# Six SBUF-to-SBUF operations of a scan stage on GpSimd instead of VectorE

## The chip, the cores and the metric

The program runs on one core of a Trainium2 chip. The core has TensorE (PE, matrix products into PSUM), VectorE (DVE), ScalarE (ACT), GpSimd (POOL) and SyncE (SP, which here only issues DMAs). They run side by side and wait for one another by semaphores that the program sets by hand. GpSimd reads and writes SBUF, not PSUM. The metric is the device time of one execution in microseconds; the median of the runs is compared.

## The reference, cut to what matters

An audio tower over 16 sequences of 249 patches with 128 channels: patch embedding, then a residual block with a selective scan of two layers, then a residual block with a mixture of 8 experts of which each token takes 2.

```python
h = tokens(x) @ W.T + pos
y = layernorm(h)
for i in range(2):
    dt = softplus(y @ Wdt[i] + bdt[i])            # 128 channels
    Bm, Cm = y @ WB[i] + bB[i], y @ WC[i] + bC[i] # 16 states
    a = exp(dt[..., None] * A[i])
    b = (dt * y)[..., None] * Bm[:, :, None, :]
    s = linear_scan(a, b)                         # s[t] = a[t] s[t-1] + b[t]
    y = relu(einsum('bldn,bln->bld', s, Cm) + D_skip[i] * y) @ Wlin[i] + blin[i]
h = h + y @ Wdec + bdec
h = h + moe(layernorm(h))                         # top 2 of 8 experts, softmax gates
```

## The kernel before, in words

Activations lie with channels on the 128 partitions and tokens along the free axis. A tile is two sequences, 498 tokens; there are 8 tiles. The scan stage has 16 slots, one for each tile and layer, in an order that interleaves two tiles: odd slots (but for the first ones) are layer 0 of a tile, even ones layer 1 of the tile before. `run_slots` gives each engine the same list of slots, and each engine has its own `slot` function, so that the order of the work is written out by hand on every engine. Slots 5 to 12 are run in a hardware loop.

A slot goes over 16 groups (steps) of 8 channels times 16 states = 128 rows. In step i, TensorE spreads dt and dx of the group over the partitions with a 0/1 matrix (L1263, L1267, into PSUM), ScalarE makes `decay = exp(dt * A)` (L611), VectorE multiplies spread dx by B in PSUM (L890, one step ahead of the scan) and scans (L911, into one of 4 `state` buffers), GpSimd multiplies the state by C (L416, into one of 8 `hc` buffers), and TensorE sums over states (L1179, every four steps). Before the scan of step i, VectorE waits until GpSimd has done the product of step i - 4.

Beside this, each slot carries work for other tiles, at steps that `place` gives as a table `at` (name of the operation: step in which each engine does it, behind its own main instruction of that step):

- `project`: dt, B and C of the slot after this one. TensorE projects (L1140, L1144, L1149, all into the PSUM bank PRE), ScalarE makes z, |z|, exp(-|z|), log(1 + .) (L473 to L485), and VectorE makes dt = max(z, 0) + log (`step`, L769) and dx = dt * y (`step_times_y`, L774). ScalarE rounds both to the matmul's short format, dt_hi and dx_hi (L507, L511), and VectorE makes the remainders dt_lo = dt - dt_hi and dx_lo = dx - dx_hi (`low_dt` L781, `low_dx` L788). SyncE copies high and low parts side by side into S_dt and S_dx (`place_split`, L313 to L327), which TensorE needs for step 0 of the next slot.
- `embed`, in most odd slots: the embedding and normalisation of a later tile. VectorE's last step is Y = cen * rstd (`normal`, L762), in step 13; TensorE projects it in step 0 of the following slot, in the middle of its queue.
- `route`: residual, normalisation, router logits, top 2 and seats in the expert queues. In even slots ScalarE makes rrstd, VectorE xn = rcen * rrstd (`route_norm`, L803) in step 3, TensorE makes the logits in step 6 (L1196) and VectorE does a chain of 19 small operations (`route_op`, L814 to L846, 32 elements wide), at most two a step, from step 5 on: "half 0" ones stand before the step's scan, "half 1" ones behind it. In odd slots the chain ends with seats (L850 to L869) in steps 4 to 6. GpSimd scatters tokens to the queues in memory (`scatter`, L405), four in each slot from slot 5 on: steps 7, 9, 11, 13 in odd slots and 0, 2, 4, 6 in even ones.

Slots 0, 1, 2 and 14 have tables of their own, in which the operations lie a few steps later. After the scan stage come the rest of the routing and 70 blocks of 128 tokens through the experts, which this change does not touch.

## Time and profile before

| | |
|---|---|
| Time, median of 3 runs | 856.63 us (856.4 to 858.06) |
| Span of the profiled execution | 853.7 us |
| PE busy | 609.9 us, 71% |
| VectorE busy | 676.6 us, 79% |
| ScalarE busy | 401.8 us, 47% |
| GpSimd busy | 530.5 us, 62% |

The span runs from the first to the last instruction of one execution that the hardware profiler took; the time measured for a run holds it and a little around it. The profiled execution's own time is given by its span only. An engine is busy while one of its instructions is executed; an instruction that has started and waits for an SBUF port counts as busy and reads as a long one. Starts and ends in the timeline are microseconds from the span's start. "idle before <- releaser" is the engine's idle time and the instruction whose end allowed it to go on. Two like instructions in a row are one row, marked x2. Consecutive instructions of one engine overlap in the rows by some hundredths of a microsecond.

### The profile page before, as it was taken

The numbers are of one execution on the slowest core, as the hardware profiler recorded it, in microseconds if no ns is written. First come the engines' busy times: TensorE is split into PE (matmuls) and PEld (weight loads), VectorE is DVE, ScalarE is ACT, GpSimd is POOL, SyncE is SP. The second block draws the span as 40 slices with busy tenths as digits, with TensorE's granted clock in tenths as the row PEclk, the third lists the DMA queues.
The fourth block names the chain that finished last, engine by engine and source line by source line (L and its number), as shares of the span: only waits on it lengthen the run. The fifth ranks groups of instructions, "written<-read, shape, count | busy, mean of one in ns | idle before, by whom it ended". The sixth has DMA issues, their size and how long they took to land. (4 is left out here: it accounts for less than half of the span.)

```text
span 853.7 us, 12759 instructions
## 1 busy us (share of the span) xinstructions
PE 609.9 (71%) x2846; PEld 339.3 (40%) x2846; DVE 676.6 (79%) x1284; ACT 401.8 (47%) x810; POOL 530.5 (62%) x522
## 2 busy tenths in 40 slices
PE   4568778777686877878687777858599779997000
PEld 1133233333233333333333233323289779997000
DVE  1299999899989989998998999799847647775212
ACT  1455465655553555555354554534256446664000
POOL 0067767666775677677567767857765667776220
PEclk9878888988976988797788876869869999999555
DMA  8510221020211202021110202020022222211332
GB/s 261 146 33 16 48 49 29 20 48 1 58 37 27 46 16 58 0 57 33 30 41 19 60 2 57 13 51 7 19 63 64 68 68 67 62 58 37 99 103 86
DMA packets 45750, 43.92 MB, mean 51 GB/s; under 512 B 10799, under 2 KB 43172, under 8 KB 45462
## 3 DMA queue, kind: packets, MB, share of 16 engines
q1 hardware_dynamic: 33542, 32.22, 15.1%
q0 software_dynamic: 8128, 9.31, 3.9%
q10 hardware_dynamic: 4048, 2.04, 0.8%
q8 instruction: 11, 0.18, 0.1%
q14 instruction: 21, 0.17, 0.1%
HBM read 15.90 MB, written 11.75 MB: 32 GB/s over the span
## 5 line engine op out<-in xcount | busy, mean ns | idle before, releaser
L416 POOL TENSOR_TENSOR hc_all<-state,C 128x498 f32<-128x498 f32 x256 | 340.2, 1335 | 198.2 <-DVE state L911 191.3
L911 DVE TENSOR_TENSOR_SCAN state<-decay,psum 128x498 f32<-128x498 f32 x256 | 300.9, 1178 | 0.0
L611 ACT ACTIVATE decay<-psum,acol 128x496 f32<-128x496 f32 x256 | 172.8, 677 | 214.2 <-PE psum L1263 213.2
L1267 PE MATMUL psum<-S_dx,spreadr 128*128 128x498 f32 x256 | 133.5, 521 | 119.6 <-DVE state L911 118.1
L890 DVE TENSOR_TENSOR psum<-psum,B 128x498 f32<-128x498 f32 x256 | 170.2, 667 | 30.1 <-PE psum L1267 29.8
L1263 PE MATMUL psum<-S_dt,spreadr 128*128 128x498 f32 x256 | 169.9, 664 | 7.6 <-DMA S_dx<-dx_lo 7.6
L1267 PEld LDWEIGHTS psum<-S_dx,spreadr 128*128 128x128 f32 x256 | 58.2, 227 | 200.9 <-DVE state L911 189.1
L1263 PEld LDWEIGHTS psum<-S_dt,spreadr 128*128 128x128 f32 x256 | 57.6, 225 | 108.2 <-issue 70.9
L436 POOL DMA_INDIRECT results<-hT,goes_now x70 | 70.5, 1008 | 44.3 <-issue 21.5
L405 POOL DMA_INDIRECT queue<-staged,seats x64 | 83.9, 1310 | 19.0 <-issue 11.8
L1345 PE MATMUL psum<-hc_all 128*128 128x128 f32 x560 | 78.6, 285 | 11.7 <-DVE hc_all L1025 11.3
L1179 PE MATMUL psum<-hc_all,gath 128*32 128x498 f32 x512 | 85.2, 747 | 0.2
L1336 PE MATMUL psum<-hT,hc_all 128*128 128x128 f32 x560 | 78.8, 286 | 0.0
L1345 PEld LDWEIGHTS psum<-hc_all 128*128 128x128 f32 x560 | 70.4, 197 | 15.4 <-issue 14.0
L1336 PEld LDWEIGHTS psum<-hT,hc_all 128*128 128x128 f32 x560 | 71.5, 200 | 1.1 <-issue 1.0
L695 ACT COPY hc_all<-moe_all 128x516 f32 x70 | 43.6, 622 | 53.5 <-DVE hc_all L1025 52.1
L1102 DVE SCALAR_TENSOR_TENSOR moe_all<-moe_all,gates,htok 125x128 f32<-125x128 f32 x24 | 6.8, 347 | 48.8 <-DMA moe_all<-results 48.8
L685 ACT ACTIVATE hc_all<-psum,hc_all 128x128 f32<-128x128 f32 x140 | 44.2, 371 | 0.7 <-PE psum L1336 0.7
L1025 DVE TENSOR_SCALAR hc_all<-psum,hc_all 128x128 f32<-128x128 f32 x140 | 42.2, 343 | 1.0 <-PE psum L1336 1.0
L1016 DVE COPY hc_all<-moe_all 128x640 f32 x70 | 35.4, 506 | 1.9 <-issue 1.1
L1033 DVE TENSOR_TENSOR hT<-psum,hc_all 128x128 f32<-128x128 f32 x70 | 20.0, 285 | 20.0 <-DMA results<-hT,goes_now 17.5
L1020 DVE COPY goes<-xg 128x1 int32 (+1 forms) x70 | 10.8, 154 | 29.9 <-issue 29.7
(155 smaller groups left out, 732.0 us busy)
## 6 DMA issues: line engine op xcount, KB each, us to landing
xg<-queue SPq DMA_DIRECT2D x70, 64.5 KB, 1.8
moe_all<-results SPq DMA_DIRECT2D x16, 250.0 KB
S_dt<-dt_hi SPq DMA_DIRECT2D x32, 124.5 KB, 2.3
S_dx<-dx_hi SPq DMA_DIRECT2D x32, 124.5 KB, 2.4
S_dt<-dt_lo SPq DMA_DIRECT2D x32, 124.5 KB, 2.3
S_dx<-dx_lo SPq DMA_DIRECT2D x32, 124.5 KB, 2.3
moe_all<-w_down SPq DMA_DIRECT2D x1, 2560.0 KB, 13.6
moe_all<-w_up SPq DMA_DIRECT2D x1, 2064.0 KB, 8.9
```

The costliest lines, as they stand in the source:

```text
L405: nc.gpsimd.indirect_dma_start(out=queue, out_offset=bass.IndirectOffsetOnAxis(ap=seats[0:n, j, k:k + 1], axis=0), in_=staged[0:n, j, k, : ...
L416: nc.gpsimd.tensor_tensor(hc[i % 8][:], state[i % 4][:], C[par][:], ALU.mult).then_inc(hc_done, 1)
L436: nc.gpsimd.indirect_dma_start(out=results, out_offset=bass.IndirectOffsetOnAxis(ap=goes_now[b][:], axis=0), in_=ysb[b][:], in_offset=None ...
L611: nc.scalar.activation(decay[i % 4][:, :, 1:LENGTH], bank(DT + i % 2).rearrange("p (b t) -> p b t", b=PER_TILE)[:, :, 1:LENGTH], ACT.Exp, ...
L685: ins = nc.scalar.activation(hid[b][:, f, :], up_out(b, f), ACT.Relu, bias=up_w[b][:, HIDDEN + f:HIDDEN + f + 1])
L890: nc.vector.tensor_tensor(bank(DX + (i + par) % 3), bank(DX + (i + par) % 3), B[par][:], ALU.mult).then_inc(b_done, 1)
L911: nc.vector.tensor_tensor_scan(state[i % 4][:], decay[i % 4][:].rearrange("p b t -> p (b t)"), bank(DX + (i + par) % 3), 0.0, ALU.mult, AL ...
L1179: ins = nc.tensor.matmul(psum[32 * quad:32 * quad + 32, NSUM * BANK:NSUM * BANK + TOK], gath[:, group(i) % 4, :], hc[i % 8][:], start=Fals ...
L1263: nc.tensor.matmul(bank(DT + i % 2), spreadr[:, g % 8, :], S_dt[par][:, g // 8, :], start=True, stop=True).then_inc(rep_dt, 1)
L1267: nc.tensor.matmul(bank(DX + (i + par) % 3), spreadr[:, g % 8, :], S_dx[par][:, g // 8, :], start=True, stop=True).then_inc(rep_dx, 1)
L1336: ins = nc.tensor.matmul(up_out(b, f), up_w[b][:, 128 * f:128 * (f + 1)], xT[b][:], start=True, stop=True)
L1345: ins = nc.tensor.matmul(bank(4 + b, 128), hid[b][:, f, :], down_w[b][:, 128 * f:128 * (f + 1)], start=(f == 0), stop=(f == FCH - 1))
```

## The change

The six operations leave VectorE's `slot` and go into GpSimd's, each behind the state product of its step and ahead of the scatter: Y (`normal`), dt (`step`), dx (`step_times_y`), dt_lo, dx_lo and xn (`route_norm`). For the first tile, before slot 0, they stay on VectorE (`first_normal`, `first_step`). Since ScalarE now writes z with Relu, dt is a plain sum of two tensors; |z| is taken from the projection in PSUM and not from z, and TensorE's projection of B, which overwrites that bank, waits for it. The low and high parts are three or so steps later. The chain of small routing operations stays on VectorE.

```diff
             def project(o):
                 return dict(wdt=o, z=o + 1, abs=o + 2, wb=o + 3, exp=o + 3, b=o + 3, ln=o + 4, dt=o + 4, wc=o + 5, c=o + 5,
-                            dx=o + 5, dt_hi=o + 6, dt_lo=o + 6, dx_hi=o + 7, dx_lo=o + 7)
+                            dx=o + 5, dt_hi=o + 9, dt_lo=o + 8, dx_hi=o + 10, dx_lo=o + 10)
...
             if second or before_last:
...
-                          c=8, dx=7, dt_hi=9, dt_lo=8, dx_hi=10, dx_lo=9,
+                          c=8, dx=7, dt_hi=11, dt_lo=10, dx_hi=12, dx_lo=12,
...
+            def normal(t, h):
+                pool.wait_ge(rstd_done, t + 1)
+                pool.wait_ge(diag_done, h + 1)
+                nc.gpsimd.tensor_tensor(Y[0][:], cen[:], rstd[:], ALU.mult).then_inc(y0_done, 1)
+
+            def step(x):
+                pool.wait_ge(zlog_done, x + 1)
+                pool.wait_ge(z_done, x + 1)
+                pool.wait_ge(dtlo_done, x)
+                nc.gpsimd.tensor_tensor(dt[:], zpre[:], zexp[:], ALU.add).then_inc(dt_done, 1)
+
+            def step_times_y(x, layer):
+                pool.wait_ge(dt_done, x + 1)
+                nc.gpsimd.tensor_tensor(dx[:], dt[:], Y[layer][:], ALU.mult).then_inc(dx_done, 1)
+
+            def low_dt(x):
+                pool.wait_ge(hi_done, 2 * x + 1)
+                for half in s_in:
+                    pool.wait_ge(half, 64 * x)
+                nc.gpsimd.tensor_tensor(dt_lo[:], dt[:], dt_hi[:].bitcast(f32), ALU.subtract).then_inc(dtlo_done, 1)
+
+            def low_dx(x):
+                pool.wait_ge(hi_done, 2 * x + 2)
+                nc.gpsimd.tensor_tensor(dx_lo[:], dx[:], dx_hi[:].bitcast(f32), ALU.subtract).then_inc(dxlo_done, 1)
+
+            def route_norm(t):
+                pool.wait_ge(r_rstd, t + 1)
+                if not early(t, 1):
+                    pool.wait_ge(r_trx, t)
+                nc.gpsimd.tensor_tensor(xn[:, 0:TOK], rcen[:], rrstd[:], ALU.mult).then_inc(r_xn, 1)
...
                     nc.gpsimd.tensor_tensor(hc[i % 8][:], state[i % 4][:], C[par][:], ALU.mult).then_inc(hc_done, 1)
+                    if embed is not None and i == at["normal"]:
+                        normal(embed, h)
+                    if project:
+                        x, l, _ = project
+                        if i == at["dt"]:
+                            step(x)
+                        if i == at["dx"]:
+                            step_times_y(x, l)
+                        if i == at["dt_lo"]:
+                            low_dt(x)
+                        if i == at["dx_lo"]:
+                            low_dx(x)
+                    if route[1] is not None and i == at["r_xn"]:
+                        route_norm(route[1])
                     if route[2] is not None and i in at["scatters"]:
                         scatter(route[2], scatter_half(h, layer), at["scatters"].index(i))
...
-                nc.scalar.activation(zpre[:], bank(PRE), ACT.Identity, bias=bdt(layer)).then_inc(z_done, 1)
-
-            def z_abs(x):
-                act.wait_ge(z_done, x + 1)
-                nc.scalar.activation(zexp[:], zpre[:], ACT.Abs).then_inc(abs_done, 1)
+                nc.scalar.activation(zpre[:], bank(PRE), ACT.Relu, bias=bdt(layer)).then_inc(z_done, 1)
+
+            def z_abs(x, layer):
+                nc.scalar.activation(zexp[:], bank(PRE), ACT.Abs, bias=bdt(layer)).then_inc(abs_done, 1)
...
                                                  bank(DX + (i + par) % 3), 0.0, ALU.mult, ALU.add).then_inc(scan_done, 1)
-                    if embed is not None and i == at["normal"]:
-                        normal(embed, h)
-                    if project:
-                        x, l, _ = project
-                        if i == at["dt"]:
-                            step(x)
...
                     if route[1] is not None:
-                        if i == at["r_xn"]:
-                            route_norm(route[1])
                         chain(at["r_chain"], route[1], i, 1)
...
             def project_b(x, layer):
-                pe.wait_ge(z_done, x + 1)
+                pe.wait_ge(abs_done, x + 1)
```

## Rows read from the trace of the kernel before

**Rows 1.** Span, and each engine's busy time, share and instructions, from the page.

```profile
span 853.7 us, 12759 instructions
...
PE 609.9 (71%) x2846; PEld 339.3 (40%) x2846; DVE 676.6 (79%) x1284; ACT 401.8 (47%) x810; POOL 530.5 (62%) x522
```

**Rows 2.** Slots 1, 7, 8, 13: stretch, length, VectorE busy in scans (count), clock, DMA.

```profile
73.50:103.80 30.30, 18.93 (x16) 0.94 0.15 34
...
277.90:315.10 37.20, 18.71 (x16) 0.87 0.15 34
315.10:352.80 37.70, 18.85 (x16) 0.77 0.15 34
...
502.80:539.40 36.60, 18.73 (x16) 0.73 0.16 36
```

**Rows 3.** Groups of VectorE by shape: count, busy us, mean ns, idle before.

```profile
L890 DVE TENSOR_TENSOR psum<-psum,B 128x498 f32<-128x498 f32 x256 | 170.2, 667 | 30.1 <-PE psum L1267 29.8
...
L762 DVE TENSOR_TENSOR Y<-cen,rstd 128x498 f32<-128x498 f32 x8 | 17.0, 2126 | 8.0 <-ACT rstd L533 8.0
L769 DVE SCALAR_TENSOR_TENSOR dt<-zpre,zexp 128x498 f32<-128x498 f32 x16 | 12.4, 776 | 5.7 <-ACT zexp L485 5.7
L774 DVE TENSOR_TENSOR dx<-dt,Y 128x498 f32<-128x498 f32 x16 | 10.4, 651 | 0.0
```

**Rows 4.** Groups of GpSimd by shape: the state product.

```profile
L416 POOL TENSOR_TENSOR hc_all<-state,C 128x498 f32<-128x498 f32 x256 | 340.2, 1335 | 198.2 <-DVE state L911 191.3 <-PE psum L1179 3.6 <-issue 2.3
```

**Rows 5.** Timeline of VectorE and GpSimd, end of slot 7: start, duration, instruction.

```profile
304.82 1.18 DVE L911 TENSOR_TENSOR_SCAN state<-decay,psum 128x498 f32<-128x498 f32 x1
305.27 1.23 POOL L405 DMA_INDIRECT queue<-staged,seats  x1 [0.19 <-issue]
305.92 3.58 DVE L762 TENSOR_TENSOR Y<-cen,rstd 128x498 f32<-128x498 f32 x1
...
306.53 2.43 POOL L416 TENSOR_TENSOR hc_all<-state,C 128x498 f32<-128x498 f32 x2
...
309.15 1.66 POOL L405 DMA_INDIRECT queue<-staged,seats  x1 [0.20 <-issue]
```

**Rows 6.** The same timeline behind Y, TensorE and VectorE.

```profile
311.82 1.86 PE L1140 MATMUL psum<-Y,wdt 128*128 128x498 f32 x2
...
314.55 0.69 DVE L890 TENSOR_TENSOR psum<-psum,B 128x498 f32<-128x498 f32 x1 [1.71 <-PE psum L1267]
...
317.50 0.68 DVE L890 TENSOR_TENSOR psum<-psum,B 128x498 f32<-128x498 f32 x1 [1.17 <-PE psum L1267]
```

**Rows 7.** Timeline of slot 8: xn, the logits, and the chain's L818.

```profile
322.52 0.65 DVE L803 TENSOR_TENSOR xn<-rcen,rrstd 128x498 f32<-128x498 f32 x1
...
323.08 0.68 DVE L890 TENSOR_TENSOR psum<-psum,B 128x498 f32<-128x498 f32 x1
323.22 0.95 PEld L1196 LDWEIGHTS psum<-wr,xn 128*125 128x125 f32 x8 [0.39 <-DVE xn L803]
...
329.70 1.58 POOL L416 TENSOR_TENSOR hc_all<-state,C 128x498 f32<-128x498 f32 x1 [0.40 <-DVE state L911]
...
330.12 1.22 DVE L818 TENSOR_TENSOR prob<-prob,small_k 125x32 f32<-125x32 f32 x1
```

**Rows 8.** Timeline of the last slot, seats part of the chain, without projection on VectorE.

```profile
585.25 0.17 DVE L854 TENSOR_TENSOR pick<-hot,seat 125x32 f32<-125x32 f32 x1
...
588.03 0.71 DVE L869 TENSOR_SCALAR plc<-plc 125x8 f32<-125x8 f32 x1
```

**Rows 9.** Timeline of the last slot, xn between two products of GpSimd.

```profile
602.31 2.94 POOL L416 TENSOR_TENSOR hc_all<-state,C 128x498 f32<-128x498 f32 x2
603.38 0.77 DVE L803 TENSOR_TENSOR xn<-rcen,rrstd 128x498 f32<-128x498 f32 x1
```

**Rows 10.** DMA issues: KB each, median us from issue to landing.

```profile
S_dx<-dx_lo SPq DMA_DIRECT2D x32, 124.5 KB, 2.3
```

More of the change, by code:

```diff
@@ L593, in _ @@
             squared(1)
+            z_abs(0, 0)
             b_rows(0, 0, 0)
-            z_abs(0)
             z_exp(0)
@@ L652, in slot @@
                             z_rows(x, l)
+                        if i == at["abs"]:
+                            z_abs(x, l)
                         if i == at["b"]:
                             b_rows(x, 1 - par, l)
-                        if i == at["abs"]:
-                            z_abs(x)
                         if i == at["exp"]:
@@ L756, in _, with first_normal, first_step @@
                                           narrow[:, l, :].unsqueeze(2).to_broadcast([128, STATES, GCH])).then_inc(consts, 1)
-            def normal(t, h):
-                dve.wait_ge(rstd_done, t + 1)
-                if h is not None:
-                    dve.wait_ge(diag_done, h + 1)
+            def first_normal():
+                dve.wait_ge(rstd_done, 1)
                 nc.vector.tensor_tensor(Y[0][:], cen[:], rstd[:], ALU.mult).then_inc(y0_done, 1)
-            def step(x):
-                dve.wait_ge(zlog_done, x + 1)
-                if not early(x, 1):
-                    dve.wait_ge(dtlo_done, x)
-                nc.vector.scalar_tensor_tensor(out=dt[:], in0=zpre[:], scalar=0.0, in1=zexp[:], op0=ALU.max,
-                                               op1=ALU.add).then_inc(dt_done, 1)
-            def step_times_y(x, layer):
-                dve.wait_ge(dt_done, x + 1)
-                nc.vector.tensor_tensor(dx[:], dt[:], Y[layer][:], ALU.mult).then_inc(dx_done, 1)
-            def low_dt(x):
-                dve.wait_ge(hi_done, 2 * x + 1)
-                if not early(x, 1):
-                    for half in s_in:
-                        dve.wait_ge(half, 64 * x)
-                nc.vector.tensor_tensor(dt_lo[:], dt[:], dt_hi[:].bitcast(f32), ALU.subtract).then_inc(dtlo_done, 1)
-            def low_dx(x):
-                dve.wait_ge(hi_done, 2 * x + 2)
-                if not early(x, 1):
-                    for half in s_in:
-                        dve.wait_ge(half, 64 * x)
+            def first_step():
+                dve.wait_ge(zlog_done, 1)
+                nc.vector.tensor_tensor(dt[:], zpre[:], zexp[:], ALU.add).then_inc(dt_done, 1)
+                dve.wait_ge(dt_done, 1)
+                nc.vector.tensor_tensor(dx[:], dt[:], Y[0][:], ALU.mult).then_inc(dx_done, 1)
+                dve.wait_ge(hi_done, 1)
+                nc.vector.tensor_tensor(dt_lo[:], dt[:], dt_hi[:].bitcast(f32), ALU.subtract).then_inc(dtlo_done, 1)
+                dve.wait_ge(hi_done, 2)
                 nc.vector.tensor_tensor(dx_lo[:], dx[:], dx_hi[:].bitcast(f32), ALU.subtract).then_inc(dxlo_done, 1)
@@ L876, in _ @@
             STEPS = 18
-            normal(0, None)
-            step(0)
-            step_times_y(0, 0)
-            low_dt(0)
-            low_dx(0)
+            first_normal()
+            first_step()
             def slot(h, layer, after, project, embed, route=(None,) * 4):
@@ L912, in slot @@
                                                  bank(DX + (i + par) % 3), 0.0, ALU.mult, ALU.add).then_inc(scan_done, 1)
-                    if embed is not None and i == at["normal"]:
-                        normal(embed, h)
-                    if project:
-                        x, l, _ = project
-                        if i == at["dt"]:
-                            step(x)
-                        if i == at["dx"]:
-                            step_times_y(x, l)
-                        if i == at["dt_lo"]:
-                            low_dt(x)
-                        if i == at["dx_lo"]:
-                            low_dx(x)
                     if route[1] is not None:
-                        if i == at["r_xn"]:
-                            route_norm(route[1])
                         chain(at["r_chain"], route[1], i, 1)
```

## The prediction, made before the changed kernel ran

> **What bounds the kernel now.** I read the engine shares first. VectorE is busy 79% of the span and GpSimd 62% [rows 1]. Then I cut the scan stage into its 16 slots, one for each 16 scans. The stage runs from 43.0 to 605.3 us, which is 562.3 us. A slot lasts 30.3 us while nothing is routed, about 37.2 us in an odd slot (layer 0, with embedding) and about 37.7 us in an even one (layer 1, with routing) [rows 2]. Next I read the costs on VectorE. A step of a slot is one multiply (667 ns) [rows 3] and one scan (1.18 us) [rows 5]. Consecutive VectorE instructions overlap by some 0.08 us: the scan at 304.82 is followed at 305.92, 1.10 us later [rows 5]. So a step is 0.58 + 1.10 = 1.68 us, and 16 steps are 27 us. What a slot lasts beyond 27 us is side work on VectorE and waiting.
>
> The diff moves some of that side work. The moved instructions take 0.65 us when nothing holds them (dx; both low parts read alike) [rows 3], 0.56 to 0.57 us of VectorE from start to start: normalisation for the router starts at 322.52 and the multiply behind it at 323.08 [rows 7]. Y is the exception: mean 2126 ns [rows 3], because in the steady odd slots it takes about 3.6 us. The timeline shows why [rows 5]. VectorE asks at 306.0 when the scan ends. GpSimd is in a scatter until 306.50, then runs two state-times-C products without a break until 308.96, and only then is Y computed, until 309.50. The next scatter, started in the gap at 309.15, is itself stretched to 1.66 us. **This is the row that decides the case:** a VectorE instruction with two SBUF inputs waits not for one GpSimd instruction but for the end of GpSimd's unbroken run. Afterwards TensorE takes 1.86 us for the two passes of the next projection, and VectorE idles 1.71 us and, a step later, 1.17 more [rows 6].
>
> **What would go from VectorE.** Dt, dx and two low parts in each of 15 projecting slots: 60 x 0.57 = 34 us, about 36 with what stretched dt now and then (its mean is 776 ns, not 650 [rows 3]). Router normalisation in seven slots: 4. Y in seven: three undisturbed at 0.57 and four at about 3.5, 16 us. The idle behind the four: 11. Together 67 us. That is the gain if GpSimd could take it all unseen.
>
> **What it costs GpSimd.** The state-times-C product has the same form, two 128x498 inputs in SBUF and one output [rows 4], and back to back two of them take 2.43 us [rows 5], so I price each moved instruction at 1.22. Bounds: 1.0 us if a form without the state read is quicker, 1.6 if it is held as the product at 329.70 is [rows 7]; I take 1.22, the row of the same shape. A scatter is 1.23 us plus 0.19 of gap and 0.03 [rows 5]. A steady slot has 16 products (19.5), four scatters (5.8) and now five moved instructions (6.1): 31.4 us, 62.8 for a pair. VectorE's pair without the moved work would be 2 x 27 plus 6.5 and 2.8 of routing chain, 63.3. So both are full, and what counts is where each waits. VectorE may run at most four states ahead (the scan waits for the product four before).
>
> **Odd slot, walked from its first scan at 0.** Scans at 1.68 apiece. After scan 4 (ends 7.9) comes the chain's fill and pick. Without dt ahead of it pick beats the product to the port, as it does in the last slot, 0.17 us [rows 8], where it took 1.17 before. The cast after scan 5 wins likewise. The tensor_scalar on plc before scan 6 does not: in the last slot it was stretched to 0.71 by one product [rows 8], and here product 5 and dx stand in an unbroken run, so it waits about 1.8. Scan 6 starts at 12.8. From product 7 at 15.8 GpSimd has, up to Y, seven products, three scatters, two low parts, Y itself and 0.37 us of a small extra instruction: 16.7 us. Y is done at 32.5 (before: 31.6, from the slot's start at 277.9 [rows 2] to the end at 309.50 [rows 5]). TensorE meets the projection in step 0 of the next slot and stands there. From the start of that projection to the next multiply were 2.73 us (311.82 to 314.55) [rows 6], so the multiply is at 35.2 and the next slot's first scan at 35.8 instead of 37.15. An odd slot saves 1.35, not the 8.6 that left VectorE: Y's path has only changed engines. Four such slots: -5.4. Odd slot 13 has no Y and is 36.6 now [rows 2]; it saves its 2.3 of moved work, 1 of pick and cast and some of the wait, -4.5.
>
> **Even slot, from its first scan at 0.** Product 0, scatter, products 1 and 2, scatter, product 3 (8.55 to 9.8), xn until 11.0. Before, xn was done at 8.0 and TensorE loaded it for the logits at once [rows 7]: it waits for xn. Now it stands 3 us, logits until 12.1, next spread until 13.3, and scan 6 starts at 14.0. In that time GpSimd runs product 4, dt, scatter, product 5, dx. Scan 6 ends at 15.2. The chain's third instruction (L818) comes there: dx is to follow product 5, then product 6, with no gap until 18.5. L818 runs at 18.6 and is done at 18.7. Before it took 1.22 behind one product and was done at 331.34, which is 16.2 after the slot's start [rows 2, 7]: +2.5. The rest of the chain asks on every half step. L825 before scan 9 finds product 8 as today and the low dt behind it (+1.2); L835 after scan 11, which finds GpSimd idle today, finds the rest of the low dx and product 11 (+1.9); 0.57 for dx_lo goes, and small shifts of the other waits bring 0.2: +2.7. **Even slot: +5.2**, in slots 6, 8, 10 and 12: +20.8. Slot 4 has no scatters, +3. Slot 14 has its dt two steps later, with the same chain and scatters: +3.5.
>
> **The rest.** Slots 0 to 2: moved work -2.85, -2.85 and -2.3, with GpSimd at 25 of 27 us. But dx_lo moves from step 9 to 12, ends there at 23.9 and its copy lands 2.3 later [rows 10], at 26.2; TensorE needs it to spread for a multiply due at 26.3. I charge +0.9 each: -5.3. Slot 3: moved work out, Y 2.0 later in an idle that exists now: -2.5. Last slot: xn behind product 14, done about 3.0 later than 604.15 [rows 9], in front of the logits that the whole routing tail waits for; L818 no longer waits 1.2 there and 0.7 leaves the slot: +1. ScalarE loses nothing: its abs now reads PSUM, and the B projection waits for it, up to 1.3 us of TensorE in even slots, inside the stall for xn (without that cover +0.4 a slot). Its high parts come three steps later and find dt done. SP's copies follow in the same order. The first tile stays on VectorE.
>
> Sum: -5.4 - 4.5 + 20.8 + 3 + 3.5 - 5.3 - 2.5 + 1 = +10.6 us. The span of the profiled execution is 853.7 us [rows 1], 2.9 below the median of 856.6, so it is an ordinary one and I add the sum to the median: **867**.
>
> The Trainium skill, page "SBUF — State Buffer", section "Who interferes with whom", has the shared pair of ports held for a whole instruction, the other engine blocked until that one ends. By that wording VectorE would get in after one product. The trace has it otherwise wherever GpSimd's next instruction was ready at the handover [rows 5], and agrees only where it was not: in the last slot VectorE slipped between two products, 0.77 us against a second product stretched (the two took 2.94) [rows 9]. The first rival is what that wording would give.
>
> **Rivals.** (1) The port passes on after each GpSimd instruction; faster. One mechanism: L818, L825 and L835 then wait 2.4, 1.2 and 1.2 less in five even slots (-24), in slot 4 3 x 1.2 (-3.6), plc's tensor_scalar 1.2 less in five odd ones (-6). 867 - 34 = 833. For it: rows 9. Against: Y in five slots and a dt in slot 14 waited through. It decides as soon as a third of its 34 us comes true: then the change is no loss. (2) TensorE's stalls feed back; slower still. It stands about 4 us for Y and 3 for xn a pair; the projection behind a stall took 1.86 us for its two passes [rows 6], the granted clock over the slot behind such a stall is 0.77 against 0.94 in slot 1 [rows 2], and if the steps after each stall run so, ten steady slots lose another 1.5: 882. For it: those rows; against: the spread has a step of slack. (3) VectorE is all that counts, the gain of 67 arrives: 790. Against: GpSimd's 62.8 a pair. (4) Gains and holdups cancel: the L818 stall falls into a scatter's gap (five times 2.4 off), 855 to 858.
>
> **How the numbers follow.** Forecast 0.50; rival 1 0.19; rival 2 0.12; rival 3 0.05; rival 4 0.14. Predicted 867. The price of a GpSimd instruction (1.0 to 1.6) moves the sum by -8 to +14 and Y's path with it. The range goes from just above rival 1 to rival 2 and a bit: 836 to 884, leaving out rival 3, half of rival 1's spread and the end of rival 2. Half of the chance of the forecast's own spread lies in 861 to 874. Within 0.2% (1.7 us, about what a measurement of this kernel tells from no change): 0.08. Faster 0.30 (rivals 1 and 3, a part of 4), slower 0.62.
>
> **What would show it.** In the new profile L818 should last 3 us and more in even slots, and L835 about 2; if both stay near 1.2 and 0.2, rival 1 holds. GpSimd should be busy some 610 us, VectorE below 640. TensorE's idle should be put down to GpSimd's Y and xn, 3 to 5 us each a pair. Odd slots should measure 35 to 36.5, even ones 42 to 43.5; slots 0 to 2 28 to 29. The prediction is wrong if even slots come out under 38, or if moved instructions take other than 1.2 to 1.6 us.

## The result, and the profile after

The changed kernel takes 866.98 us (median of 4 runs, 863.58 to 868.33) against 856.51 for the kernel before on the same chip (4 runs, 856.08 to 858.06): a ratio of 1.0122, 95% interval 1.0099 to 1.0145. It is slower by 10.5 us, and 867 was predicted. The profiled execution has a span of 866.5 us. In this document ratios leave out an execution that is over 1.5% above the fastest of its kernel; there is one, of four_dx7 (830.71 us). The total came out, but several terms of its sum did not, and they cancelled. The rest of this document takes the sum apart.

The page of the changed kernel, span and busy times, which answers to [rows 1]:

```profile
span 866.5 us, 12748 instructions
...
PE 602.9 (70%) x2846; PEld 337.4 (39%) x2846; DVE 632.4 (73%) x1210; ACT 402.4 (46%) x810; POOL 591.7 (68%) x596
```

VectorE has lost 44 us of busy time and GpSimd has gained 61, and the program is longer. Neither engine is full. The time is in waits between them.

The moved operations on GpSimd, by shape (count, busy us, mean ns, idle before):

```profile
L417 POOL TENSOR_TENSOR dt<-zpre,zexp 128x498 f32<-128x498 f32 x15 | 18.9, 1258 | 0.0
L431 POOL TENSOR_TENSOR dx_lo<-dx,dx_hi 128x498 fp32r<-128x498 f32 x15 | 18.7, 1246 | 0.0
L437 POOL TENSOR_TENSOR xn<-rcen,rrstd 128x498 f32<-128x498 f32 x7 | 8.6, 1233 | 0.0
L411 POOL TENSOR_TENSOR Y<-cen,rstd 128x498 f32<-128x498 f32 x7 | 8.6, 1232 | 0.0
```

They cost about what was assumed: 1.22 us, where two starts in a row are 1.19 to 1.22 apart (340.66 to 341.85 in slot 8 below). A row is some 0.04 longer, as rows overlap. Next, the groups that wait longer than they did, the first two answering to [rows 3] and [rows 7]:

```profile
L910 DVE TENSOR_TENSOR psum<-psum,B 128x498 f32<-128x498 f32 x256 | 169.9, 666 | 73.2 <-PE psum L1273 72.9
L841 DVE TENSOR_TENSOR prob<-prob,small_k 125x32 f32<-125x32 f32 x8 | 14.5, 1816 | 0.1
L1269 PE MATMUL psum<-S_dt,spreadr 128*128 128x498 f32 x256 | 171.0, 668 | 44.5 <-DMA S_dx<-dx_lo 44.2
L1146 PE MATMUL psum<-Y,wdt 128*128 128x498 f32 x32 | 27.4, 954 | 17.4 <-POOL Y L411 15.8 <-DVE Y L804 0.9 <-issue 0.4
L1202 PE MATMUL psum<-wr,xn 128*125 128x8 f32 x64 | 10.9, 298 | 18.6 <-POOL xn L437 18.2 <-DVE xn L826 0.4
```

VectorE's multiply (L910, before L890) waits 73.2 us for TensorE's spread, 30.1 before. TensorE in its turn waits for a copy of the low part (44 us, 8 before), for Y (16, 3 before) and for xn (18, 4 before). L841 is the chain's instruction that was L818 before.

The slots, cut from first scan to first scan as in [rows 2], in us. "Start" is the first scan of slot 0. "end" is the end of the last scan. The other kernels are the experiments below.

| | start | 0 | 1 | 2 | 3 | 4 | 5 | 6 | 7 | 8 | 9 | 10 | 11 | 12 | 13 | 14 | 15 | end |
|---|---|---|---|---|---|---|---|---|---|---|---|---|---|---|---|---|---|---|
| before | 43.0 | 30.5 | 30.4 | 30.6 | 31.6 | 37.0 | 37.3 | 37.5 | 37.2 | 37.7 | 37.1 | 37.8 | 37.1 | 37.9 | 36.6 | 37.9 | 27.9 | 605.3 |
| after | 45.8 | 35.7 | 31.4 | 32.7 | 29.6 | 34.5 | 37.1 | 41.2 | 37.0 | 39.7 | 36.0 | 41.1 | 35.8 | 40.3 | 34.3 | 37.0 | 27.9 | 616.9 |
| y_back | 46.2 | 32.9 | 31.2 | 32.6 | 29.6 | 34.5 | 34.7 | 40.6 | 33.5 | 40.1 | 33.6 | 40.1 | 33.3 | 40.4 | 32.8 | 37.9 | 27.4 | 601.5 |
| xn_back | 44.8 | 35.7 | 31.7 | 31.7 | 29.6 | 35.1 | 36.2 | 39.5 | 37.0 | 38.7 | 35.7 | 39.0 | 35.7 | 39.2 | 33.7 | 37.4 | 28.0 | 608.5 |
| proj_back | 45.0 | 33.6 | 31.8 | 29.8 | 31.2 | 38.3 | 35.8 | 41.1 | 36.6 | 39.9 | 35.7 | 41.3 | 36.6 | 39.9 | 32.9 | 38.9 | 27.2 | 615.7 |
| start_fix | 43.2 | 29.2 | 28.8 | 28.8 | 29.4 | 34.5 | 37.1 | 41.1 | 37.0 | 39.6 | 34.8 | 40.0 | 34.8 | 40.1 | 32.8 | 37.4 | 28.5 | 597.1 |
| four_only | 44.0 | 30.1 | 32.3 | 29.0 | 29.6 | 34.4 | 34.3 | 38.0 | 33.4 | 37.8 | 33.3 | 35.7 | 33.6 | 39.7 | 32.1 | 37.4 | 28.7 | 583.4 |
| four_dx7 | 42.2 | 28.5 | 30.8 | 28.9 | 29.7 | 35.1 | 32.5 | 35.7 | 33.6 | 37.7 | 33.6 | 37.9 | 33.5 | 35.8 | 33.2 | 37.5 | 28.6 | 574.6 |
| four_chain7 | 42.5 | 30.1 | 31.2 | 29.4 | 30.1 | 33.8 | 32.5 | 36.5 | 32.4 | 36.2 | 33.6 | 36.1 | 32.4 | 36.1 | 31.9 | 40.2 | 28.1 | 572.7 |

Slot 0 alone is 5.2 us longer, and the prologue 2.8: two places where the prediction had a gain or nothing. The timeline of the changed kernel in the first microseconds of slot 0 (start, duration, instruction, idle before):

```profile
45.76 1.18 DVE L931 TENSOR_TENSOR_SCAN state<-decay,psum 128x498 f32<-128x498 f32 x1
46.86 0.66 DVE L910 TENSOR_TENSOR psum<-psum,B 128x498 f32<-128x498 f32 x1
47.10 1.23 POOL L447 TENSOR_TENSOR hc_all<-state,C 128x498 f32<-128x498 f32 x1 [44.20 <-DVE state L931]
...
48.30 1.22 POOL L411 TENSOR_TENSOR Y<-cen,rstd 128x498 f32<-128x498 f32 x1
...
49.57 2.03 PE L1146 MATMUL psum<-Y,wdt 128*128 128x498 f32 x2 [3.99 <-POOL Y L411]
52.47 0.69 DVE L910 TENSOR_TENSOR psum<-psum,B 128x498 f32<-128x498 f32 x1 [3.86 <-PE psum L1273]
```

In the first slot Y of the next tile is due at step 0, and TensorE wants it at once. On GpSimd it comes behind product 0, which comes behind scan 0. TensorE stands 3.99 us with everything behind the projection in its queue, and VectorE stands 3.86 us for that.

Just ahead of slot 1's first scan (81.47), same view:

```profile
76.69 0.78 PE L1269 MATMUL psum<-S_dt,spreadr 128*128 128x498 f32 x1 [4.22 <-DMA S_dx<-dx_lo]
...
78.00 0.68 DVE L910 TENSOR_TENSOR psum<-psum,B 128x498 f32<-128x498 f32 x1 [1.95 <-PE psum L1273]
...
80.87 0.68 DVE L910 TENSOR_TENSOR psum<-psum,B 128x498 f32<-128x498 f32 x1 [2.19 <-PE psum L1273]
```

The copy of the low part lands late, and VectorE loses 1.95 and 2.19 us, where 0.9 was charged.

Slot 8, the steps in which the router's xn and the chain stand, answering to [rows 7]:

```profile
334.36 1.23 POOL L437 TENSOR_TENSOR xn<-rcen,rrstd 128x498 f32<-128x498 f32 x1
...
335.64 1.04 PE L1202 MATMUL psum<-wr,xn 128*125 128x8 f32 x8 [2.52 <-POOL xn L437]
...
337.27 0.69 DVE L910 TENSOR_TENSOR psum<-psum,B 128x498 f32<-128x498 f32 x1 [0.36 <-PE psum L1273]
...
338.20 1.22 POOL L405 DMA_INDIRECT queue<-staged,seats  x1 [0.19 <-issue]
339.06 4.08 DVE L841 TENSOR_TENSOR prob<-prob,small_k 125x32 f32<-125x32 f32 x1
339.46 1.25 POOL L447 TENSOR_TENSOR hc_all<-state,C 128x498 f32<-128x498 f32 x1
340.66 1.23 POOL L421 TENSOR_TENSOR dx<-dt,Y 128x498 f32<-128x498 f32 x1
341.85 1.23 POOL L447 TENSOR_TENSOR hc_all<-state,C 128x498 f32<-128x498 f32 x1
343.06 0.67 DVE L910 TENSOR_TENSOR psum<-psum,B 128x498 f32<-128x498 f32 x1
```

L841 works on 32 elements and lasts 4.08 us. It has to let a scatter, a product, dx and another product pass before it runs. The prediction put this wait at 3.4 us.

### The profile page after: what moved, and what is told of

Its sections match the earlier page's. It is cut to its first block and busy times, and to the rows that moved or that the text cites. A ratio compares the mean times of both kernels' runs of the same rounds, so it can differ in the third digit from the quotient of the medians.

```text
span 866.5 us, 12748 instructions
## 1 busy us (share of the span) xinstructions
PE 602.9 (70%) x2846; PEld 337.4 (39%) x2846; DVE 632.4 (73%) x1210; ACT 402.4 (46%) x810; POOL 591.7 (68%) x596
## 5 line engine op out<-in xcount | busy, mean ns | idle before, releaser
L447 POOL TENSOR_TENSOR hc_all<-state,C 128x498 f32<-128x498 f32 x256 | 318.0, 1249 | 148.1 <-DVE state L931 138.8
L910 DVE TENSOR_TENSOR psum<-psum,B 128x498 f32<-128x498 f32 x256 | 169.9, 666 | 73.2 <-PE psum L1273 72.9
L1273 PE MATMUL psum<-S_dx,spreadr 128*128 128x498 f32 x256 | 125.1, 489 | 65.3 <-DVE state L931 64.0
L405 POOL DMA_INDIRECT queue<-staged,seats x64 | 82.1, 1282 | 19.6 <-issue 12.4
L1351 PE MATMUL psum<-hc_all 128*128 128x128 f32 x560 | 78.8, 285 | 10.9 <-DVE hc_all L1031 10.6
L1031 DVE TENSOR_SCALAR hc_all<-psum,hc_all 128x128 f32<-128x128 f32 x140 | 42.2, 343 | 1.1 <-PE psum L1342 1.0
L1146 PE MATMUL psum<-Y,wdt 128*128 128x498 f32 x32 | 27.4, 954 | 17.4 <-POOL Y L411 15.8
```

Source lines behind the costliest of these rows:

```text
L405: nc.gpsimd.indirect_dma_start(out=queue, out_offset=bass.IndirectOffsetOnAxis(ap=seats[0:n, j, k:k + 1], axis=0), in_=staged[0:n, j, k, : ...
L447: nc.gpsimd.tensor_tensor(hc[i % 8][:], state[i % 4][:], C[par][:], ALU.mult).then_inc(hc_done, 1)
L910: nc.vector.tensor_tensor(bank(DX + (i + par) % 3), bank(DX + (i + par) % 3), B[par][:], ALU.mult).then_inc(b_done, 1)
L1273: nc.tensor.matmul(bank(DX + (i + par) % 3), spreadr[:, g % 8, :], S_dx[par][:, g // 8, :], start=True, stop=True).then_inc(rep_dx, 1)
L1351: ins = nc.tensor.matmul(bank(4 + b, 128), hid[b][:, f, :], down_w[b][:, 128 * f:128 * (f + 1)], start=(f == 0), stop=(f == FCH - 1))
```

## The experiments

Each kernel was timed against the kernel before on one chip, but not all on the same chip. Differences between two experiments are differences of medians; by the ratios to the kernel before they shift by up to about 1 us. "VectorE" and "GpSimd" say which engine runs an operation.

### y_back: Y alone back on VectorE

```diff
-                    if embed is not None and i == at["normal"]:      # GpSimd's slot
-                        normal(embed, h)
+                    if embed is not None and i == at["normal"]:      # VectorE's slot, behind the scan
+                        normal(embed, h)
```

> The changed kernel with Y (normalisation for the scan) back on VectorE; the other five stay on GpSimd. Theory (Y's path only changed engines): VectorE asks for the port at the end of scan 13 and waits until GpSimd's unbroken run ends, so Y is done about where it is now; the three undisturbed slots get their early Y back, slot 0's 4 us among them; in all 860 to 866, odd slots 36 to 38. Rival (moving Y is what costs the change its gain): 15 us or more come back, under 852.

Measured: 854.53 us (849.55 to 857.2), ratio 0.9973, interval 0.9952 to 0.9994. Neither number is hit; the rival is nearer. Y on GpSimd costs about 12 us. The table shows where: the five odd slots 5 to 13 sum to 180.2 us after and 167.9 here, and slot 0 gives 2.8, while the even ones 4 to 14 stay (233.8 and 233.7). The timeline of this kernel at the end of slot 7:

```profile
307.36 1.24 POOL L431 TENSOR_TENSOR dx_lo<-dx,dx_hi 128x498 fp32r<-128x498 f32 x1
308.04 2.30 DVE L817 TENSOR_TENSOR Y<-cen,rstd 128x498 f32<-128x498 f32 x1
308.55 1.24 POOL L447 TENSOR_TENSOR hc_all<-state,C 128x498 f32<-128x498 f32 x1
309.98 1.45 POOL L405 DMA_INDIRECT queue<-staged,seats  x1 [0.19 <-issue]
```

Y is still held through GpSimd's run until the gap ahead of the scatter, but for 1.65 us, not for the 2.9 of [rows 5], because the run in front of it is now shorter. In the changed kernel Y stands behind the same products in GpSimd's own queue, and is 1.23 us itself instead of 0.65. GpSimd is also further behind: Y ends 27.9 us after slot 7's start here and 33.4 us after it in the changed kernel.

### xn_back: the router's xn alone back on VectorE

```diff
-                    if route[1] is not None and i == at["r_xn"]:     # GpSimd's slot
-                        route_norm(route[1])
+                        if i == at["r_xn"]:                          # VectorE's slot
+                            route_norm(route[1])
```

> The changed kernel with xn (normalisation for the router) back on VectorE. Theory (TensorE stands for a late xn in seven slots): the wait of TensorE for xn, 2.5 us in an even slot, goes, VectorE pays 0.57; 859 to 863. Rival (what bounds the even slot is the chain's wait for the port): L841 asks earlier and waits that much longer for the same backlog, even slots stay at 40 to 41, 866 to 868.

Measured: 860.29 us (856.9 to 863.56), ratio 1.0037, interval 1.0014 to 1.0061. The theory's number holds: xn on GpSimd costs 6.7 us, most of it in the even slots (41.2, 39.7, 41.1, 40.3 become 39.5, 38.7, 39.0, 39.2). The chain's instruction (L839 here) waits 4.05 us in each of them, more than with xn on GpSimd. So the rival is there in part: some of what xn gives back goes into a longer wait of the chain (L818 of the kernel before).

### proj_back: dt, dx and both low parts back on VectorE, only Y and xn on GpSimd

```diff
-                            dx=o + 5, dt_hi=o + 9, dt_lo=o + 8, dx_hi=o + 10, dx_lo=o + 10)
+                            dx=o + 5, dt_hi=o + 6, dt_lo=o + 6, dx_hi=o + 7, dx_lo=o + 7)
...
-                          c=8, dx=7, dt_hi=11, dt_lo=10, dx_hi=12, dx_lo=12,
+                          c=8, dx=7, dt_hi=9, dt_lo=8, dx_hi=10, dx_lo=9,
...
+            def step(x):                                             # VectorE; likewise dx and the low parts
+                dve.wait_ge(zlog_done, x + 1)
+                dve.wait_ge(z_done, x + 1)
+                dve.wait_ge(dtlo_done, x)
+                nc.vector.tensor_tensor(dt[:], zpre[:], zexp[:], ALU.add).then_inc(dt_done, 1)
```

> Dt, dx and both low parts back on VectorE in their old steps; only Y and xn on GpSimd, dt as the new plain sum, z as in the changed kernel. Theory (GpSimd's backlog is what makes Y, xn and the chain wait): with four instructions less a slot on GpSimd, L841 lasts 1.2 us again, Y is done sooner than in either kernel, even slots 37 to 38, odd ones 34 to 36, in all 848 to 856. Rival (the gain so far comes from the four, the loss from Y and xn): slower than the changed kernel, 868 to 874.

Measured: 867.25 us (862.8 to 867.76), ratio 1.0115, interval 1.0079 to 1.0152. The theory falls and the rival is nearer. The whole loss of the change is there with the two normalisations (and |z| from PSUM, which this kernel keeps). Moving the four projecting operations, which the prediction blamed for the even slots, neither adds to the total nor takes from it. By slots (table), having them on GpSimd saves 5.6 us in the even ones and costs 2.6 in the odd ones and 3.0 in slots 0 to 3. Without them in GpSimd's queue the chain's instruction (L851 here) waits 1.03 us, as before the change, but now dt on VectorE waits. The timeline of this kernel in slot 8:

```profile
331.61 1.25 POOL L447 TENSOR_TENSOR hc_all<-state,C 128x498 f32<-128x498 f32 x1
332.09 3.69 DVE L810 TENSOR_TENSOR dt<-zpre,zexp 128x498 f32<-128x498 f32 x1
332.80 1.24 POOL L437 TENSOR_TENSOR xn<-rcen,rrstd 128x498 f32<-128x498 f32 x1
333.99 1.24 POOL L447 TENSOR_TENSOR hc_all<-state,C 128x498 f32<-128x498 f32 x1
335.42 1.46 POOL L405 DMA_INDIRECT queue<-staged,seats  x1 [0.19 <-issue]
```

The added xn makes an unbroken run of three, and dt waits 3.04 us through it. In the kernel before, with a run of two, dt of slot 8 took 0.73 us and got in after one product: here a run that is longer by one instruction costs VectorE more than that instruction.

### start_fix: the changed kernel with the first slots mended

Y of slot 0 is back on VectorE, z and |z| of the very first projection (ahead of slot 0) are as before the change, and dt_lo and dx_lo, still on GpSimd, are two to three steps earlier in slots 0 to 2.

```diff
+            if first or h == 2:
+                at.update(dt_lo=8, dt_hi=9, dx_lo=9, dx_hi=10)
+            if second:
+                at.update(dt_lo=8, dt_hi=9, dx_lo=9, dx_hi=10)
...
-                    if embed is not None and i == at["normal"]:
+                    if embed is not None and i == at["normal"] and not early(h, 1):
...
+                    if embed is not None and i == at["normal"] and early(h, 1):      # VectorE
...
-                pe.wait_ge(abs_done, x + 1)
+                pe.wait_ge(z_done if early(x, 1) else abs_done, x + 1)
```

> The changed kernel, three things of its start undone: the first tile's z and abs as in the kernel before (abs from SBUF, B projection not waiting for it), Y of slot 0 on VectorE, low and high parts of slots 0 to 2 two or three steps earlier (still on GpSimd). Theory (the start's losses stand by themselves): first scan back at 43.0, slot 0 down by 4 to 5 us, slots 1 to 3 by about 1.5 each in all 3; 856 to 859. Rival (GpSimd's steady load decides, the start is made up or lost elsewhere): 864 or more.

Measured: 852.94 us (845.91 to 856.87), ratio 0.9949, interval 0.9917 to 0.9982. It gains 14.0 us on the changed kernel, more than was expected. The first scan is at 43.2 again and slots 0 to 3 take 29.2, 28.8, 28.8 and 29.4, 13.2 less than in the changed kernel. The start of slot 0 in this kernel, to be held against the one above:

```profile
44.28 0.65 DVE L829 TENSOR_TENSOR Y<-cen,rstd 128x498 f32<-128x498 f32 x1
...
44.99 1.14 PE L1163 MATMUL psum<-Y,wdt 128*128 128x498 f32 x2 [1.94 <-DVE Y L829]
...
47.00 0.68 DVE L925 TENSOR_TENSOR psum<-psum,B 128x498 f32<-128x498 f32 x1 [0.38 <-PE psum L1290]
```

Five more microseconds came in slots 9 to 13 of the profiled execution (36.0, 41.1, 35.8, 40.3 and 34.3 become 34.8, 40.0, 34.8, 40.1 and 32.8), where nothing was edited. I have no row that explains them; that execution (848.59 us) is also 4.3 below the median of its kernel. Without the mistakes at the start the change is a small gain.

### four_only: the four projecting operations on GpSimd, Y and xn on VectorE, first slots mended

It is start_fix with the edits of y_back and xn_back:

```diff
-                    if embed is not None and i == at["normal"] and not early(h, 1):      # GpSimd
-                        normal(embed, h)
...
-                    if route[1] is not None and i == at["r_xn"]:                         # GpSimd
-                        route_norm(route[1])
...
+                    if embed is not None and i == at["normal"]:                          # VectorE
+                        normal(embed, h)
...
+                        if i == at["r_xn"]:                                              # VectorE
+                            route_norm(route[1])
```

> Only dt, dx and the two low parts on GpSimd; Y and xn on VectorE, and the three things of the start undone as in start_fix. Theory (the four are cheap on GpSimd, Y and xn are what must not queue behind its backlog): the three gains add, slots 29 us early, odd ones 33 to 34, even ones 39: 830 to 836. Rival (the gains overlap, because each only gives its wait to the next): 842 or more.

Measured: 831.98 us (826.84 to 837.1), ratio 0.9717, interval 0.9683 to 0.9752. The theory's number holds. Where it comes from, slot by slot against the kernel before: odd slots 5 to 13 sum to 166.7 instead of 185.3, even ones 4 to 14 to 223.0 instead of 225.8. The gain is nearly all in the odd slots. Slot 1 is 32.3 us and not 29, and there Y waits 2.29 us behind two products. The even ones are unequal, and follow where VectorE is held. In slot 12 (39.7 us) the chain's instruction (L852 here, L818 before) waits 4.06 us; in slots 6 and 8 (38.0 and 37.8) a later one waits 2.3 and another 2.9; in slot 10 (35.7) nothing waits longer than 1.7.

### four_dx7: the same, and dx two steps later in even slots

```diff
+            elif layer == 1 and not before_last and not last:
+                at.update(dx=7)
```

> four_only with dx in step 7 instead of 5 in the even slots before the last, so that behind the scatter of step 4 GpSimd has products 5 and 6 and then a scatter, and not product, dx, product. Theory (the chain's L818 waits for the end of GpSimd's unbroken run): it lasts 1.2 to 2.6 us instead of 2.6 to 4.1, even slots lose about 1.2 us each: 4 to 7 us under four_only. Rival (its length is given by something else, or dx only blocks the next one of the chain): within 2 us of four_only.

Measured: 825.29 us (818.24 to 830.71), ratio 0.9612, interval 0.958 to 0.9644. The chain's instruction (L854 here) waits 2.87 us in slots 8 and 10 (37.7 and 37.9 us long), where the one wait of this kind in four_only was 4.06: one instruction out of the run in front of it, 1.2 us off its wait. In slots 6 and 12 (35.7 and 35.8) nothing waits longer than 1.7. The theory's total holds (6.7 us under four_only), but not its account of it: the chain's instruction was to last 1.2 to 2.6 us. The two profiled executions differ by 8.0 us. Of these 3.4 lie in the even slots, unevenly (2.3 and 3.9 gained in slots 6 and 12, nothing in 8, 2.2 lost in 10), and 5.0 in the prologue and slots 0 and 1, whose code is the same (the granted clock over slot 0 is 0.87 here and 0.61 in four_only). So it is not shown that the gain comes from the edit's own place.

### four_chain7: dt, dx and the low parts later in even slots

```diff
+            elif layer == 1 and not before_last and not last:
+                at.update(dt=7, dx=7, dt_lo=9, dx_lo=11)
```

> Y and xn on VectorE, the first slots' Y as before the change, and the other four operations on GpSimd; in the even slots of the loop dt and dx both stand behind product 7, dt_lo behind 9 and dx_lo behind 11, so that behind product 6 nothing of the four is left in front of L818. Theory (L818 waits because instructions stand ready behind product 6): its wait falls from 2.9 to about 1.2 us, an even slot is 1 us shorter than with dx alone moved, 819 to 823 us. Rival (dt later makes S_dt and S_dx late for the next slot's spread): L818 falls but TensorE waits for the copies at the slot's start, 825 to 832 us.

Measured: 823.21 us (822.09 to 826.23), ratio 0.9605, interval 0.958 to 0.963. It lies 0.2 above the theory's range and below the rival's, and its interval covers that of four_dx7, so the two are not told apart. The wait fell, but to 1.7 to 2.2 us and not to 1.2. Slot 10 shows why:

```profile
380.79 2.44 POOL L453 TENSOR_TENSOR hc_all<-state,C 128x498 f32<-128x498 f32 x2
380.90 2.39 DVE L854 TENSOR_TENSOR prob<-prob,small_k 125x32 f32<-125x32 f32 x1
...
383.44 1.44 POOL L411 DMA_INDIRECT queue<-staged,seats  x1 [0.20 <-issue]
```

Two products stand back to back ahead of the scatter even with none of the moved work between them: GpSimd has fallen behind the scans. The rival is there in part: TensorE's wait for the copies grew from 39.9 us in four_dx7 to 45.2. Slot 14 grew to 40.2 as well, but its table is not edited, and I have no row for that.

### port_probe and port_probe2: the handover of the port by itself

Both compute nothing of the reference and write zeros. GpSimd runs up to four products of 128x498 in a row, and VectorE asks for one multiply with two SBUF inputs while the first is running, in port_probe behind a copy in PSUM, in port_probe2 behind a scan that reads PSUM, as in the kernel.

```diff
                 dve.wait_ge(go, n + 1)
-                nc.vector.tensor_copy(psum[:, 512:512 + N], psum[:, 0:N]).then_inc(filled, 1)
-                nc.vector.tensor_tensor(x[:, 0:size], a[:, 0:size], b[:, 0:size], ALU.mult).then_inc(probed, 1)
+                nc.vector.tensor_tensor_scan(y[:], e[:], psum[:, 0:N], 0.0, ALU.mult, ALU.add).then_inc(filled, 1)
+                nc.vector.tensor_tensor(x[:, 0:32], a[:, 0:32], b[:, 0:32], ALU.mult).then_inc(probed, 1)
```

> Nothing of the reference is computed; zeros are written. ScalarE releases GpSimd and VectorE together; GpSimd has 1 to 4 products of two 128x498 inputs in a row, VectorE a copy in PSUM of 0.6 us and then one two-input product of 32 or 498 elements in SBUF, 3 times each; in half of the cases one of the queued products waits for the copy in PSUM. Theory (VectorE waits for the end of GpSimd's unbroken run): its instruction lasts 0.6, 1.8, 3.0 and 4.2 us with 0, 1, 2 and 3 queued. Rival (the port passes on after each instruction): 0.6 to 0.8 us throughout. A third reading of the changed kernel (it passes on with one queued, not with two or three): 0.6, 0.6, 3.0, 4.2.

> A probe of the port alone: it computes nothing of the reference and writes zeros. In 48 cases VectorE runs a scan that reads PSUM, and behind it a multiply with two SBUF inputs of 32 elements, while GpSimd runs 2 to 4 products of 128x498 in a row. GpSimd's start is shifted against the scan by a ScalarE copy of 0, 64, 256 or 498 columns, and in half of the cases the last product first waits for the scan's end. Theory (behind a scan VectorE loses the port to a product that is already ready): in most cases the multiply waits through the product that runs and one more, 1.5 to 3 us. Rival (the port passes on after every instruction of GpSimd): never more than the rest of one product, 0.2 to 1.4 us, and the next product is the one stretched. If only the cases wait long in which the product waited for the scan too, the race for the port at the scan's end decides.

Measured in port_probe (199.48 us): the 32-element multiply lasted 0.71 to 0.73 us in all 24 cases, the one of 498 elements 1.22 us in all 24, however many products were queued. Measured in port_probe2 (208.4 us): 0.28 to 0.73. VectorE and GpSimd in one of its 48 cases, four products:

```profile
32.09 1.19 DVE L72 TENSOR_TENSOR_SCAN y<-e,psum 128x498 f32<-128x498 f32 x1 [2.62 <-ACT d L49]
33.19 0.34 DVE L73 TENSOR_TENSOR x<-a,b 128x32 f32<-128x32 f32 x1
...
32.22 4.83 POOL L61 TENSOR_TENSOR c<-a,b 128x498 f32<-128x498 f32 x4 [0.42 <-ACT d L50]
```

VectorE asks some 1.1 us into the first product and is through 0.34 us later, with three more products ready. In every case of both probes VectorE got in at the end of the product that ran when it asked, so the rival holds wherever a further product was queued, and the theory and the third reading fall. Only the rival's word on the next product misses: in port_probe2 no product was longer than 1.26 us, while behind the multiply of 498 elements in port_probe the next one took 1.67. VectorE asked in the first product of a run in all cases, never in a later one. The rule that I took from [rows 5], that VectorE waits for the end of the unbroken run, does not hold in these probes, so a run of ready products alone does not bring it about.

## Why the prediction was right in its total, and where its steps were wrong

The sum was +10.6, and the medians differ by 10.5. The profiled executions, from which the slots are read, differ by 12.8 (853.7 to 866.5), as the changed kernel's is the slowest of its four runs. Term by term:

| term | predicted | measured |
|---|---|---|
| prologue up to the first scan | 0 | +2.8 |
| slots 0 to 2 | -5.3 | +8.3 |
| slot 3 | -2.5 | -2.1 |
| slot 4 | +3 | -2.5 |
| odd 5, 7, 9, 11 | -5.4 | -2.9 |
| even 6, 8, 10, 12 | +20.8 | +11.3 |
| slot 13 | -4.5 | -2.3 |
| slot 14 | +3.5 | -0.9 |
| last slot and the tail | +1 | +1.1 |

**Right: the price of an instruction.** 1.23 to 1.26 us in the rows, 1.22 assumed. The bound of 1.6 was never needed. GpSimd is busy 592 us and not 610: the six took 92 us there, but its products lost 22 us (mean 1249 ns, 1335 before).

**Mostly right: Y only changes engines.** Y ends 33.4 us after slot 7's start. Predicted were 32.5, though the walk's own items add up to 16.9 and not 16.7, which makes 32.7. TensorE stands 2.75 to 3.04 us for Y. Odd slots of 35.8 to 37.1 fit "35 to 36.5" but for slots 5 and 7. The gain was about half of what was charged, and two small steps missed: the cast of the seats (L889, L865 before) waited 1.12 us behind a product, much as it had before, and the tensor_scalar on plc (L892) waited 0.55 and not 1.8. y_back puts a price on the place: 12 us.

**Right: L818 (now L841) waits through the run in even slots.** It waited 3.35, 3.91, 3.20 and 2.65 us, 3.4 predicted; TensorE's wait for xn was 2.5 in each, 3 predicted.

**Wrong: L825 and L835 (now L848 and L858).** The prediction let the same rule hold here and charged 1.2 and 1.9 a slot. L848 waited 0.7 us, as it did before, although dt_lo stood ready behind the product; L858 waited 0.65 although a product stood ready behind dx_lo. In slot 8:

```profile
346.74 1.25 POOL L447 TENSOR_TENSOR hc_all<-state,C 128x498 f32<-128x498 f32 x1 [0.58 <-DVE state L931]
347.14 0.90 DVE L848 TENSOR_TENSOR prob<-prob,small_k 125x32 f32<-125x32 f32 x1
347.95 1.23 POOL L427 TENSOR_TENSOR dt_lo<-dt,dt_hi 128x498 fp32r<-128x498 f32 x1
...
352.89 1.25 POOL L431 TENSOR_TENSOR dx_lo<-dx,dx_hi 128x498 fp32r<-128x498 f32 x1
353.39 0.80 DVE L858 TENSOR_TENSOR hot<-sml,key 125x32 f32<-125x32 f32 x1
354.09 1.26 POOL L447 TENSOR_TENSOR hc_all<-state,C 128x498 f32<-128x498 f32 x1
```

These two places behaved as the first rival said. They account for most of an even slot being +2.8 on average and not +5.2 (39.7 to 41.2 us long, 42 to 43.5 predicted). That is a mixed verdict on the step called "the row that decides the case": the wait through a whole run was real at one place of the chain and absent at two. The first rival was to decide, and the change to be no loss, once a third of its 34 us came true. With these two places and that of plc more than a third did, and the change is a loss all the same, because of the first slots below. The prediction also counts Y among the waits "in five slots" against that rival; the trace of the kernel before has four (slots 5, 7, 9 and 11).

**Wrong: slots 4 and 14.** +6.5 charged, -3.4 measured. L841 is held in neither. In slot 14 one L858 waits 2.9 through product, dt_lo and product, and the slot is still shorter. At 34.5 and 37.0 us both slots are under the 38 that the prediction had named as a sign that it is wrong. I carried the even slot's stall over to slots whose GpSimd queue I had not walked.

**Wrong: the first slots and the prologue, -5.3 charged, +11.0 measured.** Three causes, each missed or mis-sized: Y behind product 0 in slot 0 (missed: the walk of the steady slots was taken for all, and in slot 0 Y is due at step 0); the copy of dx_lo (seen, charged 0.9 a slot; it cost VectorE 4.1 at the start of slot 1); and |z| read from PSUM, which holds back TensorE's projection of B before the first scan ("ScalarE loses nothing"). That projection in the kernel before and in the changed one:

```profile
27.63 1.10 PE L1144 MATMUL psum<-Y,wb 128*128 128x498 f32 x2 [0.77 <-ACT zpre L473]
...
29.12 2.03 PE L1150 MATMUL psum<-Y,wb 128*128 128x498 f32 x2 [2.45 <-ACT zexp L521]
```

start_fix undid the three together: slots 0 to 2 became 29.2, 28.8 and 28.8, which is the 28 to 29 that the prediction gave for them. The size of the moved work was right there; the price of the order was not in the sum. Of the three, none was tried alone. In the later slots |z| is read from PSUM in every experiment, so its price there is open.

The errors of the first slots (+16.3) and of slots 4, 6, 8, 10, 12, 14 (-19.4) nearly cancel, with the odd slots' +4.7 and small rests between. That the total came out within a microsecond is luck; what was right is the kind of loss in the steady slots.

**Not seen: the second rival's slower TensorE.** Slot 8 was to run at a lower clock behind longer stalls. Stretch, length, TensorE busy in its count of instructions, granted clock and DMA of slots 7 and 8 of the changed kernel, to be held against [rows 2]:

```profile
287.94:324.90 36.96, 27.47 (x107) 0.86 0.15 35
324.90:364.62 39.72, 27.95 (x109) 0.83 0.14 32
```

The clock is 0.86 and 0.83, before it was 0.87 and 0.77. The longer stalls for Y and xn did not bring it down in these slots. The projection behind the stall for Y took 2.03 us instead of 1.86, which is all that this trace shows of the rival there.

**What is settled, what is open.** Settled: Y on GpSimd costs 12 us and xn 7; the four projecting operations gain when those two stay on VectorE (four_only 832.0), and nothing when they don't (proj_back 867.3 against 867.0); 7 to 9 us of the best kernels' gain of 31 to 34 us come with the later place in even slots (832.0, then 825.3 and 823.2), though less than half of the first 7 is seen in those slots. Open: why a VectorE instruction lets a run of two to four GpSimd instructions pass in some places and gets in after one in others. The Trainium skill, page "SBUF — State Buffer", section "Who interferes with whom", has the port locked for an instruction and the other engine blocked until it ends. Both probes agree with it, and so do L848 and L858 in the even slots from 6 to 12 (0.7 and 0.65). [Rows 5], L841, L810 in proj_back (3.04) and L817 in y_back (1.65) do not: there the measurement decides. Most of these long waits ended where GpSimd's run ended: in the 0.2 us gap ahead of a scatter, or in idle time, as that of L858 in slot 14. Not all did: in four_only, in slots 6 and 8, one of 2.3 us ended between the second product and a dt_lo that was ready. Neither a scan ahead of the request nor a product that waited for that scan made a difference in the probes; a scatter in the run was not probed.

## What to carry to other kernels

When work goes from a full engine to a half-full one, ask first who waits for each result and how soon. Results with steps of slack (dt, dx and their low parts) gained 2.8% in four_only, and 3.9 and 4.0% in the two kernels with later places; with the two that TensorE wants at once (Y, xn) moved as well, 21 us of four_only's gain of 24 were lost again (start_fix against four_only), because on the new engine they stand behind what is queued there already. Walk the first slots with their own table, not with the steady one: they decided the sign here. And try a moved instruction at more than one step: dx two steps later in the even slots went with 7 us, though where they came from is only in part shown.

## What the runs showed of the hardware that was not expected

A VectorE multiply with two SBUF inputs that asks while GpSimd runs one of several ready products gets in at the end of that product in all 90 such cases of two probes: it lasts 0.28 to 0.73 us with 32 elements and 1.22 us with 498. In the kernels the same kind of request was held for 1.65 to 4.06 us beyond its own time, through two to four instructions, and not in each turn of the loop alike: in four_dx7 in slots 8 and 10, not in 6 and 12. And the wait is not tied to size: 32 elements waited 3.91 us in slot 8 of the changed kernel, where they take 0.17.
